# A four-layer graph network: gathered groups summed in four wide products, and a table loaded in four parts

**Profiler page.** How to read it: one execution, slowest core, us unless ns; L and a number is a source line. 1 busy time by engine, 2 the same in 40 slices (tenths; PEclk the granted TensorE clock), 3 DMA queues, 4 the chain that set the end, 5 groups by cost and what they waited for, 6 DMA issues and landing times. The chain is left out here.

```text
span 5346.0 us, 72943 instructions
## 1 busy us (share of the span) xinstructions
PE 3836.6 (72%) x23943; PEld 2744.6 (51%) x23944; DVE 2295.6 (43%) x6093; ACT 1905.2 (36%) x3413; POOL 3820.9 (71%) x4018
## 2 busy tenths in 40 slices
PE   3847667666677776569986666766777776776997
PEld 2436556555444444335544555555565565653444
DVE  6669765555554454323333222323333333332121
ACT  3602444444555555301112333333333333430000
POOL 4177777777777777667755777777777777776776
PEclk7955555556665556589987999999989999988998
DMA  6712333333333333367752222323333333336774
GB/s 206 311 38 65 90 88 91 88 100 94 102 102 94 102 92 103 78 229 255 257 158 70 80 80 80 82 80 82 83 82 83 83 85 83 87 83 208 239 256 139
DMA packets 480364, 642.20 MB, mean 120 GB/s; under 512 B 137923, under 2 KB 335355, under 8 KB 472582
## 3 DMA queue, kind: packets, MB, share of 16 engines
q1 hardware_dynamic: 285188, 423.58, 23.0%
q0 software_dynamic: 126832, 185.13, 14.8%
q10 hardware_dynamic: 67986, 28.96, 2.0%
HBM read 464.29 MB, written 177.73 MB: 120 GB/s over the span
## 5 line engine op out<-in xcount | busy, mean ns | idle before, releaser
L2004 PE MATMUL layer_sum_ps<-layer_sel,layer_msg 128*128 128x128 f32 (+14 forms) x7808 | 1093.7, 292 | 1117.4 <-DVE layer_hidden_acc L1654 540.6
L1236 POOL DMA_INDIRECT layer_msg<-snd_table,idx_src x1536 | 1458.5, 950 | 545.2 <-issue 462.9
L1236 POOL DMA_INDIRECT layer_msg<-rel_table,idx_rel x1536 | 1475.6, 961 | 482.4 <-issue 462.6
L2004 PEld LDWEIGHTS layer_sum_ps<-layer_sel,layer_msg 128*97 128x97 f32 (+2 forms) x7808 | 980.0, 208 | 1348.4 <-issue 1333.0
L1458 ACT CAST layer_strip<-layer_unit_ps 128x1000 fp8e4<-128x1000 f32 (+4 forms) x931 | 785.0, 886 | 986.9 <-PE layer_unit_ps L2045 872.2
L2045 PE MATMUL layer_unit_ps<-layer_frame_hot,layer_low_hot 128*128 128x100 bf16 (+6 forms) x4292 | 787.8, 357 | 134.6 <-ACT layer_strip L1458 71.5
L1236 POOL DMA_INDIRECT layer_msg<-h_table,idx_src x704 | 674.0, 957 | 272.1 <-issue 208.8
L1645 DVE TENSOR_TENSOR layer_msg<-layer_pre_ps,layer_msg 128x512 f32<-128x512 f32 x392 | 271.1, 692 | 1276.9 <-DMA layer_msg<-snd_table,idx_src 1167.7
L2062 PE MATMUL layer_panel_ps<-layer_piece,layer_pairs 128*128 128x504 fp8e4 (+3 forms) x2940 | 655.1, 377 | 35.3 <-DMA layer_piece<-counts 35.3
L2045 PEld LDWEIGHTS layer_unit_ps<-layer_frame_hot,layer_low_hot 128*128 128x128 bf16 x4292 | 483.7, 146 | 339.0 <-ACT layer_strip L1458 200.4
L1654 DVE TENSOR_TENSOR acc<-acc,layer_sum_ps 64x72 f32 (+13 forms) x584 | 120.7, 207 | 1163.5 <-PE layer_sum_ps L2004 1047.7
(11 more groups left out here) (255 smaller groups left out, 3325.6 us busy)
## 6 DMA issues: line engine op xcount, KB each, us to landing
layer_piece<-counts SPq DMA_DIRECT2D x42, 1575.0 KB
layer_attr<-in_edge_attr_dram SPq DMA_DIRECT2D x790, 64.0 KB
rel_table<-first_rows SPq DMA_DIRECT2D x98, 512.0 KB, 2.8
counts<-layer_strip SPq DMA_DIRECT2D x30, 1543.5 KB, 6.0
layer_piece<-counts SPq DMA_DIRECT2D x24, 1600.0 KB
layer_piece<-counts SPq DMA_DIRECT2D x18, 1562.5 KB
layer_rcv<-rcv_table SPq DMA_DIRECT2D x396, 64.0 KB, 1.9
counts<-layer_strip SPq DMA_DIRECT2D x16, 1568.0 KB, 5.9
```

Source lines behind the costliest of these rows:

```text
L1236: nc.gpsimd.indirect_dma_start(msg[g][:, u, 0:2 * D if dense else width], None, of, bass.IndirectOffsetOnAxis(ap=idx[:, at:at + 1], axis=0 ...
L2004: last = nc.tensor.matmul(sum_ps[g % 2][0:sums, 0:span], msg[g][:, u, c0:c1], sel[j][:, u, 0:span], start=n_part == 0, stop=n_part == len( ...
```

**Starting point.**

| what | value |
| --- | --- |
| median of 3 runs | 5353.68 us (5345.15 to 5359.69) |
| profiled execution, its own time | 5347.78 us |
| its span | 5346.0 us |
| TensorE products, busy over the span | 3836.6 us (72%) |
| GpSimd, busy | 3820.9 us (71%) |
| VectorE, busy | 2295.6 us (43%) |
| layer 1: load of `pairs` issued | 2284.6 us |
| layer 1: TensorE busy in 2400 to 2500, 2500 to 2600, 2600 to 2700 us | 97.83, 99.26, 99.02 us |
| layer 1: VectorE busy in the same | 34.45, 34.85, 36.50 us |
| layer 1: TensorE busy in 2320 to 2400 us | 67.59 us of 80 |
| layer 3: TensorE busy in 5060 to 5160 us | 92.21 us |
| layer 3: first gather begins | 4842.56 us |

**Computes.**

```python
h = jnp.maximum(_layernorm(x, axis=-1), 0.0)
# layer 1
agg = jax.ops.segment_sum(h[src], dst, num_segments=12500)
x = x + jnp.concatenate([h, agg], axis=1) @ W.T + b
# layer 3
msg = jnp.concatenate([h[row], edge_attr], axis=1) @ W1 + b1
agg = jax.ops.segment_sum(msg, col, num_segments=12500)
x = x + jnp.concatenate([h, agg], axis=1) @ W2 + b2
```

**Change tried.** In layers 1 and 3 a group's product takes all 128 columns of a tile of `msg` as weights, so there are four products in place of eight, and `sum_ps` gets 128 rows: the sums of the high halves above those of the low halves. VectorE adds the two halves to `acc` one after the other. The load of `pairs` is cut into four parts, issued in turn with the first three pieces, each with its own semaphore, which TensorE waits for ahead of the first panel's piece that uses it.

```diff
-        pair_in = sem(name + "pair_in")
+        pair_in = [sem(name + f"pair_in{s}") for s in range(PIECES)]
...
+        low_added = sem(name + "low_added")
...
+                def load_pairs(s):
+                    of = slice(-(-s * PIECE // KW), min(-(-(s + 1) * PIECE // KW), NB))
+                    sp.dma_start(pairs[:, of, :], pair_table[of].rearrange("b p c -> p b c")
+                                 ).then_inc(pair_in[s], 16)
+
                 if dense:
-                    sp.dma_start(pairs[:, :, :], pair_table.rearrange("b p c -> p b c")).then_inc(pair_in, 16)
-                    for s in range(RING):
-                        load_piece(s)
+                    for s in range(PIECES):
+                        load_pairs(s)
+                        if s < RING:
+                            load_piece(s)
...
                     to = acc[0:sums, bass.ds(base, span)]
+                    if dense:
+                        nc.vector.tensor_tensor(to, to, sum_ps[g % 2][D:2 * D, 0:span], ALU.add).then_inc(low_added, 1)
+                        dve.wait_ge(low_added, n * PER + g + 1)
                     nc.vector.tensor_tensor(to, to, sum_ps[g % 2][0:sums, 0:span], ALU.add).then_inc(acc_added, 1)
...
-                    parts = [(u, t * D, t * D + sums) for u in range(TILES) for t in range(2 if dense else 1)]
-                    for n_part, (u, c0, c1) in enumerate(parts):
-                        last = nc.tensor.matmul(sum_ps[g % 2][0:sums, 0:span], msg[g][:, u, c0:c1], sel[j][:, u, 0:span],
-                                                start=n_part == 0, stop=n_part == len(parts) - 1)
+                    rows = 2 * D if dense else sums
+                    for u in range(TILES):
+                        last = nc.tensor.matmul(sum_ps[g % 2][0:rows, 0:span], msg[g][:, u, 0:rows], sel[j][:, u, 0:span],
+                                                start=u == 0, stop=u == TILES - 1)
...
                     if part == 0:
+                        if k == 0:
+                            pe.wait_ge(pair_in[s], 16)
                         pe.wait_ge(piece_in[at % RING], 16 * (at // RING) + 16)
...
                 if dense:
-                    pe.wait_ge(pair_in, 16)
                     for z in range(LAST_STEP):
```

**Forecast.** Layer 3 was taken as bound by GpSimd's gathers, layer 1's end by TensorE. 10 - 2.4 + 1 gave about 9 us less: 5345 us, between 5334 and 5358 us.

**Effect.** The kernel needs nearly the same time, 0.23% less.

The kernel with the change takes 5339.1 us (median of 12 runs, 5332.73 to 5345.44), beside 5352.08 us (median of 12, 5345.15 to 5360.29) for the kernel before. The ratio is 0.9977 with a 95% interval of 0.9968 to 0.9985: 0.23% less, 12 to 13 us.

What follows compares the result with a forecast made beforehand.

Steps and rivals of the forecast that it cites:

- main term: Layer 1, TensorE's group sums: some 68 groups after about 2400 us each save 0.15 us, 10 us in all.
- The price of a group: Layer 1, TensorE: eight products at some 45 ns each; four double-width products take less, but not half, saving 0.15 us.
- strongest rival: 128-column loads take twice as long, TensorE saves nothing, additions delay VectorE: about 5364 us; no chance of its own given.
- The sum in layer 1: Layer 1 ends behind TensorE; earlier savings are waited for again, some 68 groups at 0.15 us count: 10 us.
- The relay of the last eight groups: Layer 1's last eight groups, already gathered: the second addition lengthens the relay between engines, 8 x 0.3 = 2.4 us lost.
- The split load worth nothing: Layers' starts: first product perhaps 8 us earlier in each, but waits for gathers take it back: 0 us.
- Layer 3 set by its gathers: Layer 3: 384 gathers at 1.25 us bound it; faster TensorE wins at most some 3 us, put at 1 us.

**Why the prediction was right in the time, and too small in its main term.**

**What made the kernel faster.** In layer 1, TensorE's in-order stream of panel products (the table of counted edges by `pairs`), group sums and node work sets the end, and a group became 0.35 us cheaper in it (twelve panel products with a group took 3.07 us from start to start before, 2.72 us after). With the four wide products alone and the load left whole, the kernel took 5332.7 us beside 5344.6 us, a ratio of 0.9977, the same as with the whole change (5339.1 us beside 5352.1 us, 0.9977). The split load alone gave 1.0001.

**The price of a group was mis-sized.** The prediction took a group as eight products of some 45 ns each, took four products with weights twice as wide to cost less than the eight narrow ones, but more than half, and put the saving at 0.15 us a group. It was 0.35 us. Two runs part it. Eight products of 128 columns saved 0.21 us with the number left at eight; four products of 64 columns saved 0.13 us with the width left at 64; together that is 0.34 us. So wide weights weren't dearer but cheaper, and the larger part of the gain is theirs. Nor do they take longer to load, as the prediction's strongest rival had it; the loads between 2420 and 2740 us, before and after (shortest, median and longest, in ns):

```profile
L2004 PEld LDWEIGHTS layer_sum_ps<-layer_sel,layer_msg x480: 106/113/117, 2426.3 to 2737.8; 128*64 128x64 f16 x160
L2014 PEld LDWEIGHTS layer_sum_ps<-layer_sel,layer_msg x252: 95/98/99, 2419.9 to 2732.8; 128*128 128x128 f16 x126
```

A product more costs 33 to 35 ns at either width here. The narrow group pays a fixed price at its two edges: 0.42 us pass between the weight load before it and its own first load, which starts only with its product, and the products behind it start late as well. The wide group's first load runs 0.22 us ahead, under the panel's last product. The trace of the kernel before shows that the price sits at the turn from one width to the other, in both directions, and not in the narrow load as such. These are the last load and product of a narrow group, and the loads and the product of the panel behind it:

```profile
2610.15 0.11 PEld L2004 LDWEIGHTS layer_sum_ps<-layer_sel,layer_msg 128*64 128x64 f16 x1
2610.18 0.20 PE L2004 MATMUL layer_sum_ps<-layer_sel,layer_msg 128*64 128x72 f16 x1
2610.30 0.11 PEld L2062 LDWEIGHTS layer_panel_ps<-layer_piece,layer_pairs 128*128 128x128 f16 x2
2610.31 0.39 PE L2062 MATMUL layer_panel_ps<-layer_piece,layer_pairs 128*128 128x512 fp8e4 x1
```

Inside the group the narrow load runs 0.03 us ahead, which is the whole spacing of the group's products, some 33 ns. The wide load behind the group, like the narrow load ahead of it, starts only with its product, which comes 0.13 us after the last narrow one. All 31 groups between panel products from 2420 to 2740 us show this. The Trainium skill, page "TensorE: Matmul & The Clock Gate", section "Step-by-step: what each phase is for", says that the next weights can be loaded while the present product runs; this case's trace agrees for a load of the same width as the one before it (0.22 us ahead of a wide product behind wide ones, 0.03 us ahead of a narrow one behind narrow ones) and not where the width changes (0 us ahead). Why a change of width bars it, no run here shows.

**The sum in layer 1.** The prediction counted 68 groups at 0.15 us, 10 us, behind the first stretch of the layer, in which TensorE waits for gathers. Up to the fourth panel's end the layer did gain nothing (131.4 us before, 131.7 us after). From the fourth to the fifteenth panel it gained 17.2 us (343.3 against 326.1 us). About 64 groups are summed in it (88 groups over 15 panels, eleven of them), and 64 x 0.35 us is 22 us. Part of it went to waits: TensorE's waits in that stretch rose from 0.8 to 6.1 us, above all for VectorE before the node blocks' transposes. The waits of the kernel before, 2416 to 2760 us:

```profile
PE layer_post_ps L2095 <- DVE layer_h L1833: 0.8, 3, 0.4
```

And of the kernel after, 2417 to 2744 us (us in total, times, longest):

```profile
PE layer_post_ps L2107 <- DVE layer_h L1843: 5.3, 9, 1.3
PE layer_sum_ps L2014 <- DMA layer_msg<-h_table,idx_src: 0.8, 1, 0.8
```

22 us less these 5.3 us of further waits is the 17 us seen. The sum comes out in two more kernels: eight wide products (64 x 0.21 us, less 2.9 us of further waits, is 10.5 us; 11.6 us were gained) and four narrow ones (64 x 0.13 us, less 2.0 us, is 6.3 us; 6.6 us were gained). VectorE made the same two additions in both, and TensorE waited for it 3.3 and 2.8 us there, against 5.3 us in the full change, which fits a wait that grows as TensorE comes sooner; what the additions add by themselves was not parted. The prediction had no term for these waits.

**The relay of the last eight groups** was forecast to lose 2.4 us. The loop's stretch went from 13.7 to 15.2 us: 1.5 us lost. With one addition and the split load it was 13.9 us, in the runs with two additions 14.7 to 15.8 us, so the mechanism is right, in the place named: 16.2 us gained by the end of the static work, 1.5 us lost here and 0.9 us behind it leave 13.8 us.

**The split load worth nothing** was right as far as the runs can tell, with a step missing. The first product did start 6.7 us sooner into the layer. The prediction let waits for gathers take that back; the first to take it was VectorE's clearing of `acc`, 10.62 us in front of the first one-hot, which made TensorE wait 6.4 us for it. With the load alone the kernel took 5345.2 us beside 5344.6 us, a ratio between 0.9992 and 1.001; layer 1 was 3.1 us shorter in its one trace, which that interval doesn't exclude.

**Layer 3 set by its gathers** was right. It took 503.4 us before, 503.5 us after, and 501.0 to 501.7 us in all four experiments, whatever a group's sum cost. TensorE's waits for its gathers in layer 3, before and after (us in total, times, longest), took up what a group saved:

```profile
PE layer_sum_ps L2004 <- DMA layer_msg<-h_table,idx_src: 29.6, 19, 3.8
PE layer_sum_ps L2014 <- DMA layer_msg<-h_table,idx_src: 44.0, 24, 4.9
```

The 1 us that the prediction gave to it isn't there. In all, the forecast of about 9 us less stands against 12 to 13 us. That it came so near is partly luck: the saving per group was more than twice what was forecast, and waits that had not been counted took a quarter of it back.

**What to carry to other kernels.**

Price a group of small products between large ones from the start of the products before it to the start of those behind it, not by its busy time: here the busy lengths showed 0.16 of the 0.35 us saved. Where narrow weights sit between full-width ones, filling the width can pay even without fewer products: eight at 128 columns were 0.08 us cheaper here than four at 64. Before a load is moved earlier, look at what its consumer needs next; here a one-hot behind a 10.62 us clear and gathers at 1.25 us each took back most or all of the 6.7 us by which the split load let the first product start sooner.

**What the runs showed of the hardware.**

With 72 moving columns and a granted clock of 1.00, one more product with its own weight load cost 33 ns at 64 weight columns and 35 ns at 128: the width of the weights made no difference there. A group of 64-column weights between 128-column ones cost 0.21 to 0.22 us once, however many products it had: the first load on either side of the group started only with its product, while loads of unchanged width ran ahead.
